# Gate logits as four extra columns of the down and the output projection, in place of eight accumulating VectorE products per batch

### Which function is being tuned?

```python
def ffn(x, ...):                                   # x is already layernormed
    x = x + mla_attention(rmsnorm(x, norm1_w), Wq, Wdkv, Wuk, Wuv, Wo, ln_g, ln_b)   # 16 heads of 8, causal
    x = x + moe(rmsnorm(x, norm2_w), gate_w, gate_b, W1, b1, W2, b2)
    return x
# mla_attention: latent = layernorm(x @ Wdkv.T); k, v = latent @ Wuk.T, latent @ Wuv.T; q = x @ Wq.T
#                ... softmax(q k / sqrt(8)) v, joined over heads ... @ Wo.T
# moe: logits = x @ gate_w.T + gate_b; top = argmax(logits)   (4 experts)
#      each token through its one expert: relu(x @ W1[e].T + b1[e]) @ W2[e].T + b2[e]
x = x + ffn(layernorm(x), ...)
```

### What was edited?

Because the row after attention is the normalised row plus the output projection, its product with the gate is the sum of two products. The four gate vectors are multiplied into both projections: the down projection's moving operand goes from 64 to 68 columns (`down`), the output projection's from 128 to 132 (`over`, the output matrix with its product with the gate). GpSimd rescales the first part by a per-row ratio, and VectorE adds the two parts in one instruction ahead of the residual sum. `score` goes. The combined matrices are made once, between the prologue's warm-up products and its last products. The diff, cut to its core (the new semaphores' declarations are left out):

```diff
 SROWS = 4 * DH + 1
+LG, DG = 64 + 4, 128 + 4
 RING = 4
...
         parts = sb("parts", [P, 2, 2, T], F16)
-        lat = sb("lat", [P, TT, L])
+        lat = sb("lat", [P, TT, LG])
         lst = sb("lst", [P, TT, 6])
...
         rr = sb("rr", [P, TT])
-        dot = sb("dot", [P, TT, E, D], BF16)
+        turned = sb("turned", [P, D + E])
+        down = sb("down", [P, LG])
+        over = sb("over", [P, DG])
+        ratio = sb("ratio", [P, NT])
+        early_part = sb("early_part", [P, NT, E])
         logit = sb("logit", [P, TT, E])
...
                 wait(act, latn_ok, TT * b)
-                act.activation(lat[:].rearrange("p t l -> p (t l)"), MISC[:, 0:TT * L], ACT.Copy).then_inc(lat_sb, 1)
+                wait(act, early_ok, b)
+                act.activation(lat[:].rearrange("p t l -> p (t l)"), MISC[:, 0:TT * LG], ACT.Copy).then_inc(lat_sb, 1)
             if u == 6:
...
-            act.wait_ge(w2_in, 16)
+            act.wait_ge(w2_ok, 1)
+            act.activation(down[:, 0:L], w2[:, WDKV:WDKV + L], ACT.Copy).then_inc(gate_sb, 1)
+            act.activation(over[:, 0:D], w2[:, WOF:WOF + D], ACT.Copy).then_inc(gate_sb, 1)
+            act.wait_ge(gate_pe, 1)
+            act.activation(turned[:], MISC[:, 0:D + E], ACT.Copy).then_inc(gate_sb, 1)
+            act.activation(down[:, L:LG], MISC[:, D:D + E], ACT.Copy).then_inc(gate_sb, 1)
+            act.wait_ge(gate_pe, 2)
+            act.activation(over[:, D:DG], MISC[:, T:T + E], ACT.Copy).then_inc(gate_sb, 1)
             act.wait_ge(vst_ok, 3)
...
                                            ALU.pow).then_inc(a_rstd, 1)
+                        pool.wait_ge(a_rstd, b + 1)
+                        settle(pool, b)
+                        now = ratio[:, bass.ds(TT * b, TT)]
+                        pool.tensor_tensor(now, ars[:, 1, :], aeps[:, 1, :], ALU.mult).then_inc(ratio_ok, 1)
+                        pool.wait_ge(ratio_ok, 2 * b + 1)
+                        settle(pool, b)
+                        pool.tensor_tensor(now, now, ars[:, 0, :], ALU.mult).then_inc(ratio_ok, 1)
                     if u == 4 and has(i + 2):
...
                         pool.tensor_tensor(lrs[:], leps[:], half[:, 0:TT], ALU.pow).then_inc(l_rstd, 1)
+                        pool.wait_ge(ratio_ok, 2 * b + 2)
+                        settle(pool, b)
+                        now = ratio[:, bass.ds(TT * b, TT)].rearrange("p (t e) -> p t e", e=1)
+                        pool.tensor_tensor(early_part[:, bass.ds(TT * b, TT), :], lat[:, :, L:LG],
+                                           now.broadcast_to([P, TT, E]), ALU.mult).then_inc(early_ok, 1)
                     if u == (1 if not has(i) else 6 if not has(i + 1) else 7) and has(i - 1):
...
             for t in range(TT):
-                ins = pe.matmul(MISC[:, P * t:P * t + P], attnT[:, P * t:P * t + P], w2[:, WOF:WOF + P],
+                ins = pe.matmul(MISC[:, DG * t:DG * t + DG], attnT[:, P * t:P * t + P], over[:],
                                 start=True, stop=True)
...
                 for t in range(TT):
-                    ins = pe.matmul(MISC[:, L * t:L * t + L], hT[:, P * t:P * t + P], w2[:, WDKV:WDKV + L],
+                    ins = pe.matmul(MISC[:, LG * t:LG * t + LG], hT[:, P * t:P * t + P], down[:],
                                     start=True, stop=True)
...
             keep_warm(WARM)
+            pe.wait_ge(ids, 4)
+            pe.wait_ge(w2_in, 16)
+            pe.wait_ge(w4_ok, 3 + E + 1)
+            pe.transpose(MISC[:, 0:D], w2[:, WOF:WOF + D], ident[:])
+            for e in range(E):
+                ins = pe.matmul(MISC[:, D + e:D + e + 1], w4[0:1, GATE + D * e:GATE + D * e + D], ident[0:1, 0:1],
+                                start=True, stop=True)
+            ins.then_inc(gate_pe, 1)
+            pe.wait_ge(gate_sb, 4)
+            pe.matmul(MISC[:, T:T + E], turned[:, 0:D], turned[:, D:D + E], start=True, stop=True).then_inc(gate_pe, 1)
             for b in range(B):
...
             pe.wait_ge(x1_ok, 4)
-            pe.wait_ge(w4_ok, 3 + E)
+            pe.wait_ge(gate_sb, 5)
             for i, par in steps(pe, -2, B):
...
                 for t in range(TT):
-                    dve.bn_stats(lst[:, t, :], lat[:, t, :]).then_inc(l_stats, 1)
+                    dve.bn_stats(lst[:, t, :], lat[:, t, 0:L]).then_inc(l_stats, 1)
                 for t in range(TT):
...
                 for t in range(TT):
-                    dve.tensor_scalar(latn[:, t, :], lat[:, t, :], lmv[:, t, 0:1], lrs[:, t:t + 1],
+                    dve.tensor_scalar(latn[:, t, :], lat[:, t, 0:L], lmv[:, t, 0:1], lrs[:, t:t + 1],
                                       ALU.subtract, ALU.mult).then_inc(latn_ok, 1)
...
-        def score(dve, b):
-
-            dve.wait_ge(x2_ok, b + 1)
-            for t in range(TT):
-                for e in range(E):
-                    dve.scalar_tensor_tensor(out=dot[:, t, e], in0=tile_of(XN, b, t), scalar=1.0,
-                                             in1=w4[:, GATE + D * e:GATE + D * e + D], op0=ALU.mult, op1=ALU.mult,
-                                             accum_out=logit[:, t, e:e + 1]).then_inc(logit_ok, 1)
-
         def choose(dve, b, step):
...
             if step == 0:
-                dve.wait_ge(logit_ok, TT * E * (b + 1))
+                dve.wait_ge(logit_ok, b + 1)
                 dve.wait_ge(rr_ok, b + 1)
...
                         dve.wait_ge(xn1_ok, TT * (b + 1))
-                        dve.tensor_tensor(tile_of(XN, b, 0, TT), MISC[:, 0:T], tile_of(XN, b, 0, TT),
-                                          ALU.add).then_inc(x2_ok, 1)
+                        dve.wait_ge(early_ok, b + 1)
+                        settle(dve, b)
+                        made = MISC[:, 0:TT * DG].rearrange("p (t d) -> p t d", t=TT)
+                        dve.tensor_tensor(logit[:], made[:, :, D:DG], early_part[:, bass.ds(TT * b, TT), :],
+                                          ALU.add).then_inc(logit_ok, 1)
+                        x2 = tile_of(XN, b, 0, TT).rearrange("p (t d) -> p t d", t=TT)
+                        dve.tensor_tensor(x2, made[:, :, 0:D], x2, ALU.add).then_inc(x2_ok, 1)
                     if u == 5 and has(i + 2):
...
                         prep_dve(dve, i + 2, 0)
-                    for b, _ in due(i, u, par, 0, (B - 1, 7), (B, 1)):
-                        score(dve, b)
                     if falls(i, u, B - 1, 7):
```

More of the change, by code:

```diff
@@ L227, in build @@
         av_sb, nbias_ok = sem("av_sb"), sem("nbias_ok")
+        gate_pe, gate_sb, ratio_ok, early_ok = sem("gate_pe"), sem("gate_sb"), sem("ratio_ok"), sem("early_ok")
         x_in = [sem(f"x_in{c}") for c in range(4)]
```

### What did one profiled run look like?

How to read it: one execution, slowest core, us unless ns; L and a number is a source line. 1 busy time by engine, 2 the same in 40 slices (tenths; PEclk the granted TensorE clock), 3 DMA queues, 4 the chain that set the end, 5 groups by cost and what they waited for, 6 DMA issues and landing times. The chain is left out here.

```text
span 384.0 us, 7086 instructions
## 1 busy us (share of the span) xinstructions
PE 314.4 (82%) x1898; PEld 217.8 (57%) x1899; DVE 229.5 (60%) x717; ACT 121.3 (32%) x285; POOL 162.0 (42%) x318
## 2 busy tenths in 40 slices
PE   1878524579999899899899899899899983698884
PEld 0423213333566676676667666677667762398773
DVE  3858022327346585886886776786765687055552
ACT  1012001211434443534525524535315331043330
POOL 9598012000322333435436425436316365136664
PEclk9999855565599999999999999999989997889999
DMA  8800671110300401302302202302300001523310
GB/s 280 321 1 1 21 39 38 27 27 2 54 2 9 49 0 21 37 3 51 36 0 58 28 0 49 34 0 53 30 2 28 2 29 41 125 70 80 95 55 20
DMA packets 18585, 17.43 MB, mean 45 GB/s; under 512 B 2168, under 2 KB 16504, under 8 KB 18432
## 3 DMA queue, kind: packets, MB, share of 16 engines
q1 hardware_dynamic: 15136, 9.01, 14.7%
q10 hardware_dynamic: 2048, 4.96, 5.2%
q0 software_dynamic: 1376, 3.16, 2.6%
HBM read 8.25 MB, written 4.27 MB: 33 GB/s over the span
## 5 line engine op out<-in xcount | busy, mean ns | idle before, releaser
L566 POOL TENSOR_SCALAR_AFFINE_SELECT probs<-probs 128x256 f32<-128x256 f32 x128 | 51.4, 425 | 122.6 <-ACT probs L477 122.4
L730 PE MATMUL PS<-probs,vst 128*128 128x256 f32 x256 | 82.6, 405 | 1.9 <-POOL probs L566 1.6
L477 ACT ACTIVATE probs<-PS 128x768 f32<-128x768 f32 x64 | 51.8, 811 | 96.8 <-PE PS L716 96.7
L1094 DVE TENSOR_REDUCE mx<-PS 128x2 f32<-128x512 f32 x64 | 42.7, 686 | 28.3 <-PE PS L751 27.6
L732 PEld LDWEIGHTS PS<-probs,vst 128*128 128x128 f32 x256 | 50.3, 196 | 7.3
L732 PE MATMUL PS<-probs,vst 128*128 128x128 f32 x256 | 50.7, 281 | 0.0
L730 PEld LDWEIGHTS PS<-probs,vst 128*128 128x128 f32 x256 | 39.6, 195 | 6.3 <-POOL probs L566 1.8
L1097 DVE TENSOR_REDUCE mx<-PS 128x4 f32<-128x512 f32 x32 | 22.0, 689 | 24.6 <-PE PS L758 24.5
L749 PE MATMUL PS<-ks,qs 32*128 32x256 f16 x128 | 26.6, 290 | 12.2 <-DMA ks<-parts 12.2
L1017 PE MATMUL PS<-second,vst 128*128 x152 | 32.1, 299 | 0.7 <-ACT vst L542 0.7
L1079 DVE RECIPROCAL rec<-avs 64x128 f32<-64x128 f32 x32 | 30.1, 945 | 3.9 <-ACT avs L494 3.0
(11 more groups left out here) (191 smaller groups left out, 559.3 us busy)
## 6 DMA issues: line engine op xcount, KB each, us to landing
vst<-sorted_rows SPq DMA_DIRECT2D x19, 128.5 KB, 2.1
qs<-parts SPq DMA_DIRECT2D x32, 64.0 KB
ks<-parts SPq DMA_DIRECT2D x32, 64.0 KB
w<-pack ACTq DMA_DIRECT2D x1, 1040.5 KB, 9.9
X<-x SPq DMA_DIRECT2D x4, 256.0 KB, 8.7
second<-pack ACTq DMA_DIRECT2D x4, 256.0 KB, 10.5
w<-pack ACTq DMA_DIRECT2D x1, 674.0 KB, 7.5
sorted_rows<-blank SPq DMA_DIRECT2D x5, 128.5 KB, 4.4
```

The lines of the kernel that those rows point to most:

```text
L477: act.activation(probs[:, u % RING, :], EX[u % 2][:, 0:CHUNK], ACT.Exp, scale=SCALE).then_inc(exp_ok, 1)
L566: pool.affine_select(out=blocks, in_=blocks, compare_op=ALU.is_ge, fill=0.0, base=0, pattern=[[0, 2], [1, P]], channel_multiplier=-1).then ...
L730: pe.matmul(out, vst[:, par, 0, h, :], probs[:, u % RING, T * j:T * j + T], start=(h % 8 == 0), stop=False, skip_group_check=True)
L1094: dve.tensor_reduce(mx[:, par, 1, 4 * g + 2 * r:4 * g + 2 * r + 2], bank.rearrange("p (h k) -> p h k", h=2), AX_X, ALU.max).then_inc(max_o ...
```

### What were the times without the change?

| | before |
|---|---|
| times of 3 runs | 388.64, 389.64, 399.01 us; median 389.64 |
| profiled execution, span | 384.0 us, 7086 instructions |
| TensorE (PE) busy | 314.4 us, 82% |
| TensorE weight load (PEld) busy | 217.8 us, 57% |
| VectorE (DVE) busy | 229.5 us, 60%, 717 instructions |
| ScalarE (ACT) busy | 121.3 us, 32%, 285 instructions |
| GpSimd (POOL) busy | 162.0 us, 42%, 318 instructions |

### What was expected?

TensorE was taken to set the pace in the pipelined batches. Terms of 0 to -1 us in the batches and +0.2 each for tail, columns and prologue were summed to about 389.3 us, no change; range 386.2 to 392.3.

### What happened to the run time?

The changed kernel took 372.88 us, median of 4 runs (370.76 to 377.35), against 389.14 us before, median of 4 (386.41 to 399.01): ratio 0.96, 95% interval [0.9521, 0.9678]. It is about 16 us faster. The ratios in this document leave out executions that ran in a slower state of the chip at a lower granted clock, so they are not quite the quotients of these medians.

What follows compares the result with a forecast made beforehand.

Steps and rivals of the forecast that it cites:

- the term for the batches: Pipelined batches: removing the gate products from VectorE saves 0 to 1 us in all, as its slack absorbs them.
- a gain above 2%: Whole kernel: faster by over 2% only if VectorE were the hidden pace of the steps; chance 0.05.
- VectorE is not the pace of a step: Pipelined batches: TensorE sets the pace, and VectorE waits for it 2.3 us in all before rotating q and k.
- the last gate's products were hidden: Last batch's gate: products end at 321.16 us, the reciprocal root at 321.32, so removing them gains nothing there.
- the 0.2 forecast: Tail: the new addition ahead of the residual sum costs at most 0.36 us, likely 0.2.
- The slower way that was named: Three GpSimd operations delay masks, TensorE waits 0.6 us a step, prologue adds 1 us: 395 us; slower by over 2%, chance 0.05.
- the combined matrices, forecast to be made while TensorE waits for a transfer: Prologue: made within TensorE's 3.17 us wait for the transfer ending at 51.03; counted at 0 to 0.5 us.
- The removed products were put at 3.2 us a batch: VectorE in the batches: eight products at 319 + 80 ns each, 25 us over eight batches.
- The four added columns, put at 0.2 us in all: TensorE's projections: four more columns on 32 products cost an estimated 0.2 us in all.
- the prediction's sum: Whole kernel: 0 to -1 us in the batches, +0.2 tail, +0.2 columns, +0.2 prologue, about 389.3 us.
- 0 to -0.3 us a step: Each step of the batches: the expected saving at best from the removed VectorE products.

### Why was the prediction wrong?

**The main cause.** The change made the tile `lat` 32 bytes per partition larger, which moved the starts of `qs` and `ks`, the tiles in which q and k are stacked for TensorE, from 224 to 0 modulo 256. The transfers that write them, in rows of 512 bytes, then took 33 to 36 ns a packet and not 53 to 69 ns, and TensorE's wait for the keys fell from 12.2 to 2.8 us. With 32 unused bytes added to the kernel before, and nothing else changed, it took 373.93 us, ratio 0.961 [0.9545, 0.9674]; the changed kernel with its old addresses restored took 387.13 us, ratio 0.990 [0.9851, 0.9953]. With only the two tiles moved it took 374.62 us, ratio 0.962. The gate's new arithmetic has a small part at most in the measured 0.96: 0.3% between the medians at the new addresses (372.88 against 373.93 us), 0.5 to 1.5% at the old.

**The step that failed** is the term for the batches, forecast at 0 to -1 us. The prediction found the right wait: TensorE's only long idle time in the batches stood ahead of the row maxima, on the transfer of the keys. It then asked only whether VectorE *starts* that transfer later or earlier, and took its duration as fixed. The duration changed, by a line of the diff that the prediction doesn't mention (`lat` from `L` to `LG` columns). The prediction also held that a gain above 2% would need VectorE to be the hidden pace of the steps; the gain came without that. Five steps, from the start of one output projection to the next, took:

```
kernel before                        27.81  27.94  29.81  28.23  28.21 us    sum 142.0
changed kernel                       26.59  26.54  26.69  26.65  25.12 us    sum 131.6
changed kernel, old addresses        27.79  28.09  29.74  28.30  28.44 us    sum 142.4
kernel before, 32 unused bytes       26.57  26.49  26.64  26.65  25.15 us    sum 131.5
kernel before, qs and ks at 64       27.36  27.38  27.80  27.67  26.17 us    sum 136.4
```

The batches gave 10.4 of the 12.6 us between the two profiled spans, not 0 to 1. The eight products a batch are absent in the third row and present in the fourth: a step differs by no more than 0.3 us for them in either layout. With the tiles at 64 modulo 256 the steps lie in between, as the packets do.

In these five steps TensorE's wait for the keys was 1.54, 1.58, 1.87, 1.87 and 1.76 us before and 0.32, 0.17, 0.32, 0.29 and 0.19 after. In the first, second and fourth the step became shorter by just what its wait lost (1.22, 1.41 and 1.58 us). In the third and the fifth it became shorter by 1.57 and 1.52 us more than that; before, each of these two held a stretch of 3.4 us at half the granted clock, and after neither did.

**The clock.** In the kernel before, a wait of 1.87 us ended at 217.21 us, and from 219.1 us the granted clock stood at half (1.2 GHz) for 3.4 us, in which TensorE was busy throughout. Three stretches of the kernel before (PE, PEld, DVE, ACT and POOL busy us, then the clock, DMA share, GB/s):

```profile
215.00:219.00 4.00, 2.13 (x16) 1.15 (x15) 2.63 (x7) 0.53 (x2) 0.37 (x1) 1.00 0.09 7
219.10:222.50 3.40, 3.40 (x14) 2.35 (x12) 1.50 (x5) 1.55 (x4) 0.77 (x2) 0.50 0.00 0
223.00:227.00 4.00, 4.00 (x27) 2.98 (x28) 3.77 (x10) 0.98 (x2) 1.19 (x4) 1.00 0.00 0
```

A second such stretch lay at 277.1 us, in the fifth step, after a wait of 1.76 us; the wait of 1.87 us that ended at 247.01 was followed by none. In the changed kernel, the clock stayed at full speed (2.4 GHz) from 109.6 to 311.0 us. Both stretches are also in the run with the old addresses (219.2 and 277.3 us) and in neither run that moved the tiles to 0 modulo 256. So they come and go with the tiles' addresses. What decides after which wait the clock falls was not shown.

Outside the five steps, 0.8 us of the difference lie ahead of them. The 0.3 us between the last two output projections are the removed products': that stretch took 13.24 and 13.23 us in the two kernels without them and 13.54 and 13.55 with them, at new addresses as at old ones. The last 1.1 us lie behind the last projection, where the kernel before and its version with the old addresses had one more stretch of 3.4 us at half clock (at 335 us) than the changed kernel.

**What held.** That VectorE is not the pace of a step: the kernel with all its products and the new layout is as fast as the changed one within 0.3% (373.93 and 372.88 us). That the last gate's products were hidden behind the reciprocal root of the squares, for which the choice of the expert waits anyway. The timeline of the changed kernel's last gate:

```profile
307.45 0.17 DVE L1271 TENSOR_TENSOR logit<-PS,early_part 128x8 f32<-128x8 f32 x1 [0.81 <-PE PS L818]
307.54 0.42 DVE L1274 TENSOR_TENSOR XN<-PS,XN 128x256 f32<-128x256 f32 x1
...
309.04 0.72 POOL L688 TENSOR_TENSOR rr<-sqe,half 128x2 f32<-128x2 f32 x1
...
309.87 0.36 DVE L1144 TENSOR_TENSOR logit<-logit,rr 128x8 f32<-128x8 f32 x1 [1.92 <-POOL rr L688]
```

VectorE now idles 1.92 us for the root, where it idled 0.26 us with the products. The new addition delays the residual sum by 0.09 us, not by the 0.2 forecast. From the start of the last output projection to the start of the choice it is 3.26 us before (318.16 to 321.42) and 3.17 after (306.70 to 309.87). The one place near the end where the removed products showed is the 0.3 us between the last two output projections. The slower way that was named, three more GpSimd operations a batch that push the masks late, and 1 us in the prologue, did not come: TensorE's wait for masks at its wide weighted sums stayed small (1.6 us in all before, 1.3 after). And the combined matrices, forecast to be made while TensorE waits for a transfer, were ready in time, as the timeline of the changed kernel's prologue shows:

```profile
48.93 0.59 PE L952 MATMUL PS<-turned 128*128 128x4 f32 x2 [5.53 <-ACT down L481]
...
51.05 1.23 PE L959 MATMUL PS<-kqv,circ 64*128 64x128 f32 x8 [0.37 <-DMA circ<-soft]
```

The last products of the making start at 48.93 us and the products that wait for the second transfer at 51.05, where they stood at 51.03 before.

**Terms that were mis-sized** without harm. The removed products were put at 3.2 us a batch, count times mean duration. Busy time fell by 16.2 us (229.5 to 213.3), some 2.0 us a batch with the one new addition already set against it: the rows of neighbouring instructions overlap, and in the kernel before eight products ran from 210.78 to 212.77 us. The four added columns, put at 0.2 us in all, made a product of the down projection 1 ns longer (262 to 263) and one of the output projection 2 ns (300 to 302), about 0.1 us over the 32 records of each. And the prediction's sum doesn't close: from 389.64 us the middle of its terms leads to 389.7, not 389.3, and 0 to -0.3 us a step over eight steps would be 0 to -2.4, not 0 to -1. Beside the miss of 16 us neither counts.

### What carries over to other kernels?

When a diff changes the size of any on-chip tile, list the start addresses of the tiles behind it, and look at those that a transfer on the critical path writes in short rows. If a change pays more than its arithmetic can, run the old kernel with the same bytes of unused padding before crediting the idea. And where an engine waits on a transfer, the forecast needs two terms, when the transfer starts and how long it takes; check the second by the packets' time, not only by their number and size.

### What did the runs show of the hardware?

- Copies from on-chip memory to on-chip memory in rows of 512 bytes took 33 to 36 ns a packet (means by burst) with the destination's rows starting at 0 modulo 256, 48 to 60 at 64, and 53 to 70 at 224, with the same source. This was with the 16 engines sharing 1,024 such packets a batch, in eight copies that each write 8 partitions. The first 64 packets of a burst took 34 to 36 ns in the mean at every offset; the costly ones, up to 101 ns in the mean of a microsecond at 224, come later in it. That looks like a cost of throughput and not of each row by itself. Why the write side costs more off the boundary wasn't tried: offsets other than these three, the source's own offset, and rows written to more partitions stayed untested.
- The Trainium skill, "DMA: Bandwidth & Descriptors", section "How a descriptor splits into AXI transactions", says that a descriptor is cut at 256-byte boundaries, and that one that doesn't start on a boundary has its first transaction start at the boundary below it, with the bytes before the start fetched unused, in beats of 32 bytes. The section says this of reads; here the write side moved and the source stayed at 64 modulo 256. As an estimate by its counting, a row of 512 bytes would need 16 beats at 0, 18 at 64 and 23 at 224. The order is the measured one. The sizes are not: the estimate gives 1.13 and 1.44 times the beats at 0, and the mean packet over all ten bursts was 35 ns at 0, 54 at 64 and 63 at 224, 1.6 and 1.8 times. So the cutting may be the reason, which no run shows.
- In the kernel before, six waits of TensorE for the keys of 1.24 to 1.87 us lie in the batches; two of them (1.87 us ending at 217.21, 1.76 at 275.13) were followed, 1.9 and 2.0 us after their end, by 3.4 us at half the granted clock, and one as long (1.87 at 247.01) was not. With the two tiles at 64 modulo 256, waits of 0.81 to 1.45 us were followed by none, nor were the changed kernel's five in its steps, of 0.17 to 0.32 us.
